# A second PSUM bank for the exponents, one instead of two for the convolved projections, and a new order of calls

### Which function is being tuned?

```python
xn = layernorm over channels (x)
zxbcdt = einsum('bchw,dc->bdhw', xn, in_proj_w)
z, xBC, dt = zxbcdt[:, :512], zxbcdt[:, 512:1152], zxbcdt[:, 1152:]
xBC = silu(depthwise 3x3 convolution of xBC + conv_b)
xs, Bm, Cm = xBC[..., :512], xBC[..., 512:576], xBC[..., 576:]   # 8 heads of 64
dt = softplus(dt + dt_bias);  A = -exp(A_log)
y = chunked scan: Ldec = exp(Acs[q] - Acs[s]) where s <= q
    Y_diag = (C.B * Ldec) @ (xs*dt);  Y_off = C @ state * exp(Acs)
    state  = decayed state + B @ (decayed xs*dt)
y = (y + D * xs) * silu(z)
y = y * rsqrt(mean(y*y) + 1e-5) * rms_w
out = x + einsum('bld,cd->blc', y, out_proj_w)
```

### Which lines change?

`u_ps` goes from two banks to one and `d_ps` from one to two (bank `j` for half `j` of the heads). The waits follow: a projection into `u_ps` waits for the last tap of the block before, and `exponents` for the `masked` two before it. The lists of calls of all five engines are reordered, and SyncE's list runs one step longer. The operations themselves and their numbers are the same.

```diff
-        u_ps = bank("u_ps", 2)
-        a_ps, m_ps, d_ps, t_ps, y_ps, s_ps = (bank(n) for n in ("a_ps", "m_ps", "d_ps", "t_ps", "y_ps", "s_ps"))
+        u_ps, d_ps = bank("u_ps", 1), bank("d_ps", 2)
+        a_ps, m_ps, t_ps, y_ps, s_ps = (bank(n) for n in ("a_ps", "m_ps", "t_ps", "y_ps", "s_ps"))
...
 # project_u
-                        before, q = (t, m - 2) if m >= 2 else (t - 1, m + 1)
+                        before, q = (t, m - 1) if m >= 1 else (t - 1, len(VT) - 1)
                         pe.wait_ge(sem["conv_step"], count("conv_step", before, NT * q + NT - 1))
-                        dst = u_ps[:, u_bank(t, m), :]
+                        dst = u_ps[:, 0, :]
...
 # exponents (exps and masked: d_ps[:, 0, :] becomes d_ps[:, j, :] too)
-                pe.wait_ge(sem["m_ready"], count("m_ready", n, 2 * k + j - 1))
-                pe.matmul(d_ps[:, 0, :], sum_s[0:SROWS, n.j % 2, tok],
+                pe.wait_ge(sem["m_ready"], count("m_ready", n, 2 * k + j - 2))
+                pe.matmul(d_ps[:, j, :], sum_s[0:SROWS, n.j % 2, tok],
```

More of the change, by code:

```diff
@@ L103, in unrolled @@
 def unrolled(body):
-    for j in range(FIRST - 1, LAST + 6):
+    for j in range(FIRST - 1, LAST + 7):
         body(At(j, 0))
@@ L262, in per_head @@
             return ap.unsqueeze(2).to_broadcast([P, h, w])
-        def u_bank(t, m):
-            return (3 * t.j + m) % 2
         A_USES = (("z", -2, 1, "z_ready", 1), ("z", -2, 3, "z_ready", 3), ("u", 0, 3, "tap_made", NT - 1),
@@ L346, in step @@
             def step(t):
+                place(t - 4, 0)
+                load_residual(t - 5)
+                place_last(t - 3, 1)
+                store(t - 5)
+                place(t - 4, 1)
+                place_last(t - 3, 2)
                 turn_y(t - 4, 3)
-                place_last(t - 3, 1)
+                place_last(t - 3, 0)
+                place(t - 4, 2)
+                turn_y(t - 3, 0)
                 turn_y(t - 3, 1)
+                load(t - 3)
                 turn_y(t - 3, 2)
[L351 to L359, removed]
             unrolled(step)
@@ L549, in step @@
             def step(t):
+                off(t - 1, 3)
+                g_and_b(t - 1, 3)
+                exponents(t - 1, 3, 0)
+                mean(t - 1)
+                exponents(t - 1, 3, 1)
+                diag(t - 1, 3)
                 x_turn(t - 1, 3)
                 project_u(t - 1, 4)
-                exponents(t - 1, 3, 1)
+                state(t - 1, 3)
+                exponents(t, 0, 0)
+                project_out(t - 1, 0)
+                exponents(t, 0, 1)
                 x_turn(t, 0)
-                project_out(t - 1, 0)
-                exponents(t, 0, 0)
+                g_and_b(t, 0)
+                off(t, 0)
+                var(t - 1)
+                state(t, 0)
                 project_u(t, 0)
-                var(t - 1)
-                off(t, 0)
-                g_and_b(t, 0)
                 project_out(t - 1, 1)
-                exponents(t, 0, 1)
                 diag(t, 0)
-                state(t, 0)
                 project_z(t, 0)
-                project_u(t, 1)
                 project_z(t, 1)
@@ L568, in step @@
                 project_z(t, 2)
+                project_u(t, 1)
                 project_z(t, 3)
-                exponents(t, 1, 0)
-                g_and_b(t, 1)
                 x_turn(t, 1)
                 diag(t, 1)
+                project_u(t, 3)
+                g_and_b(t, 1)
                 project_dt(t)
+                exponents(t, 1, 0)
                 state(t, 1)
-                x_turn(t, 2)
                 exponents(t, 1, 1)
-                project_u(t, 3)
+                decays(t)
                 g_and_b(t, 2)
                 off(t, 2)
-                decays(t)
                 exponents(t, 2, 0)
+                x_turn(t, 2)
                 state(t, 2)
@@ L585, in step @@
                 exponents(t, 2, 1)
-                g_and_b(t, 3)
                 project_u(t, 2)
[L588 to L592, removed]
             steps(pe, step)
@@ L664, in exps @@
                     act.wait_ge(sem["d_done"], count("d_done", n, 2 * k + j))
-                    act.activation(d_ps[:, 0, :], d_ps[:, 0, :], ACT.Exp).then_inc(sem["e_ready"], 1)
+                    act.activation(d_ps[:, j, :], d_ps[:, j, :], ACT.Exp).then_inc(sem["e_ready"], 1)
             def square_y(t, c):
@@ L769, in step @@
             def step(t):
-                taps(t - 1, 5, 7)
+                normalise(t - 1, 1)
+                taps(t - 1, 4, 5)
+                y_upper(t - 1, 1)
+                exps(t - 1, 2, 1)
+                taps(t - 1, 5, 6)
+                normalise(t - 1, 2)
+                y_upper(t - 1, 2)
+                taps(t - 1, 6, 9)
+                softplus(t - 1)
+                exps(t - 1, 3, 0)
+                exps(t - 1, 3, 1)
                 split_mid(t - 1)
-                taps(t - 1, 7, 8)
-                exps(t - 1, 3, 0)
-                taps(t - 1, 8, 9)
                 square_y(t - 1, 3)
                 square(t - 1)
[L777 to L780, removed]
+                taps(t - 1, 9, 12)
+                exps(t, 0, 0)
+                taps(t - 1, 12, 13)
                 square_y(t, 0)
                 taps(t - 1, 13, 14)
-                exps(t, 0, 0)
                 rms_of(t, 0)
+                exps(t, 0, 1)
                 rstd_of(t - 1)
-                taps(t - 1, 14, 17)
+                taps(t - 1, 14, 15)
                 normalise(t, -1)
-                taps(t - 1, 17, 18)
+                taps(t - 1, 15, 16)
                 y_upper(t, -1)
-                exps(t, 0, 1)
+                taps(t - 1, 16, 18)
                 silu_x(t)
@@ L793, in step @@
                 silu_z(t, 0)
+                silu_z(t, 1)
                 y_upper(t, 0)
-                silu_z(t, 1)
-                silu_bc(t)
+                xn_upper(t)
                 silu_z(t, 2)
                 silu_z(t, 3)
+                silu_bc(t)
                 to_exp(t)
+                square_y(t, 1)
+                taps(t, 0, 2)
                 exps(t, 1, 0)
-                square_y(t, 1)
-                xn_upper(t)
                 exps(t, 1, 1)
-                taps(t, 0, 1)
+                taps(t, 2, 3)
                 square_y(t, 2)
-                taps(t, 1, 2)
+                taps(t, 3, 4)
+                decays(t)
                 rms_of(t, 2)
                 exps(t, 2, 0)
[L809 to L817, removed]
             steps(act, step)
@@ L933, in masked @@
                         dve.wait_ge(sem["ydiag_done"], count("ydiag_done", n, k - 2))
-                    dve.scalar_tensor_tensor(em[:, k % 2, 4 * j:4 * j + 4, :], heads(d_ps[:, 0, :], h=4), 1.0,
+                    dve.scalar_tensor_tensor(em[:, k % 2, 4 * j:4 * j + 4, :], heads(d_ps[:, j, :], h=4), 1.0,
                                              gm[:, k % 2, :].unsqueeze(1).to_broadcast([P, 4, P]),
@@ L993, in convolve @@
                     (u0, u1), (o0, o1) = shifted(dx_)
-                    src = u_ps[:, u_bank(t, m), :].rearrange("p (r w) -> p r w", r=ROWS)
+                    src = u_ps[:, 0, :].rearrange("p (r w) -> p r w", r=ROWS)
                     if i == 0:
@@ L1012, in step @@
             def step(t):
+                off_scale(t - 1, 2)
+                x_tokens(t - 1, 2)
+                convolve(t - 1, 17, 18)
+                new_state(t - 1, 2)
+                masked(t - 1, 2, 0)
+                split_rest(t - 1)
+                sum_y(t - 1, 2)
                 y_rest(t - 1, 1)
-                sum_y(t - 1, 2)
-                small(t - 1, 3)
                 masked(t - 1, 2, 1)
-                split_rest(t - 1)
-                convolve(t - 1, 16, 17)
+                convolve(t - 1, 18, 19)
@@ L1019, in step @@
                 off_scale(t - 1, 3)
                 y_rest(t - 1, 2)
-                convolve(t - 1, 17, 19)
+                convolve(t - 1, 19, 20)
+                small(t - 1, 3)
                 center(t - 1)
+                convolve(t - 1, 20, 22)
                 masked(t - 1, 3, 0)
+                sum_y(t - 1, 3)
+                convolve(t - 1, 22, 23)
                 x_tokens(t - 1, 3)
-                sum_y(t - 1, 3)
-                convolve(t - 1, 19, 20)
+                masked(t - 1, 3, 1)
@@ L1027, in step @@
+                convolve(t - 1, 23, 24)
                 new_state(t - 1, 3)
-                convolve(t - 1, 20, 21)
-                masked(t - 1, 3, 1)
-                convolve(t - 1, 21, 22)
+                convolve(t - 1, 24, 25)
                 finish(t - 1, 0)
-                convolve(t - 1, 22, 24)
+                convolve(t - 1, 25, 26)
+                small(t, 0)
+                convolve(t - 1, 26, 27)
                 x_tokens(t, 0)
-                convolve(t - 1, 24, 25)
-                small(t, 0)
+                masked(t, 0, 0)
@@ L1036, in step @@
+                new_state(t, 0)
                 off_scale(t, 0)
```

(58 more changed lines are left out.)

### What did one profiled run look like?

One profiled execution on the slowest core, in us unless ns is written; L12 is line 12 of the kernel. 1 busy time (PEld: TensorE's weight loads), 2 busy tenths in 40 slices (PEclk: granted clock), 3 DMA queues, 4 the chain that ended last, 5 costly groups with the idle time before them and its releaser, 6 DMA issues. The chain is left out here.

```text
span 2695.9 us, 74727 instructions
## 1 busy us (share of the span) xinstructions
PE 2557.1 (95%) x24067; PEld 1621.6 (60%) x24067; DVE 2485.5 (92%) x4308; ACT 2401.0 (89%) x4456; POOL 2438.5 (90%) x2346
## 2 busy tenths in 40 slices
PE   2699999999999999999999999999999999999997
PEld 0356666566665666656666666665666566665664
DVE  5799999999998999989999899998999999999984
ACT  2799999899998999989999899998999899999984
POOL 3899999899999999989999899998999899999972
PEclk9799999999999999999999999999999999999999
DMA  1022322222322322322322232322322222322223
GB/s 57 25 50 65 65 73 73 66 66 66 74 64 67 63 75 71 75 59 65 73 65 73 56 75 66 79 59 66 73 66 73 66 65 67 79 58 65 65 57 72
DMA packets 349010, 178.00 MB, mean 66 GB/s; under 512 B 299168, under 2 KB 299168, under 8 KB 348448
## 3 DMA queue, kind: packets, MB, share of 16 engines
q1 hardware_dynamic: 348576, 172.76, 27.1%
HBM read 68.86 MB, written 33.55 MB: 38 GB/s over the span
## 5 line engine op out<-in xcount | busy, mean ns | idle before, releaser
L1199 POOL TENSOR_TENSOR acc<-acc,pr 128x504 f32<-128x504 f32 (+4 forms) x1104 | 1228.6, 1116 | 72.7 <-ACT pr L765 22.4
L1009 DVE SCALAR_TENSOR_TENSOR acc<-u_ps,cw_sb,acc 128x504 f32<-128x504 f32 (+5 forms) x1656 | 1139.3, 694 | 8.3
L765 ACT ACTIVATE pr<-a_ps,cw_sb 128x504 f32<-128x504 f32 (+2 forms) x1024 | 656.5, 670 | 42.8 <-POOL acc L1199 35.0
L526 PE MATMUL y_ps<-skip_w,xs 128*64 128x128 f32 x4096 | 412.3, 278 | 4.7 <-DVE yb L944 4.7
L530 PE MATMUL y_ps<-xdt,em 128*64 128x64 f32 x8192 | 413.5, 221 | 0.0
L1115 POOL TENSOR_TENSOR yb<-yb,z 128x512 f32<-128x512 f32 x256 | 325.9, 1273 | 96.8 <-DVE yb L951 96.6
L530 PEld LDWEIGHTS y_ps<-xdt,em 128*64 128x64 f32 x8192 | 380.4, 138 | 0.0
L456 PE MATMUL m_ps<-ynt,wo_sb 128*128 128x512 f16 x1536 | 355.9, 382 | 13.4 <-issue 12.5
L935 DVE SCALAR_TENSOR_TENSOR em<-d_ps,gm_btok 128x512 f32<-128x512 f32 x512 | 349.7, 683 | 17.3 <-ACT d_ps L665 17.3
L665 ACT ACTIVATE d_ps<-d_ps 128x512 f32<-128x512 f32 x512 | 300.8, 587 | 34.5 <-PE d_ps L471 28.9
L403 PE MATMUL u_ps<-xn,w_sb 128*128 128x512 f16 x1152 | 284.8, 384 | 3.4 <-DVE acc L1009 1.8
(11 more groups left out here) (134 smaller groups left out, 5050.1 us busy)
## 6 DMA issues: line engine op xcount, KB each, us to landing
xb<-in_x SPq DMA_DIRECT2D x64, 512.0 KB, 4.1
xr<-in_x SPq DMA_DIRECT2D x64, 512.0 KB, 4.0
out<-xr SPq DMA_DIRECT2D x64, 512.0 KB, 3.3
sum_s<-pieces SPq DMA_DIRECT2D x768, 2.0 KB
sum_q<-pieces SPq DMA_DIRECT2D x384, 4.0 KB, 1.9
ynt<-yh SPq DMA_TRANSPOSE x256, 3.2
z<-in_w_in SPq DMA_DIRECT2D x1, 1160.0 KB, 5.2
z<-in_w_out SPq DMA_DIRECT2D x1, 512.0 KB, 5.9
```

Source lines behind the costliest of these rows:

```text
L526: pe.matmul(y_ps[q:q + P // 2, 0, j * P:(j + 1) * P], xs[:, n.j % 2, j, k * P + q:k * P + q + P // 2], skip_w[:, j, :], start=True, stop=F ...
L765: last = act.activation(pr[:, add % NPR, r:r + nr, u0:u1], src[:, r:r + nr, u0:u1], ACT.Copy, scale=w)
L1009: last = dve.scalar_tensor_tensor(dst, src[:, r:r + nr, u0:u1], w, dst, ALU.mult, ALU.add)
L1199: last = pool.tensor_tensor(dst, dst, pr[:, q % NPR, r:r + nr, u0:u1], ALU.add)
```

### What were the times without the change?

| | |
|---|---|
| time, median of 3 | 2694.41 us (2693.18 to 2699.35) |
| the profiled execution | 2697.69 us, its span 2695.9 us |
| mean granted TensorE clock | 0.988 |
| busy: TensorE | 2557.1 us, 95% |
| busy: VectorE | 2485.5 us, 92% |
| busy: GpSimd | 2438.5 us, 90% |
| busy: ScalarE | 2401.0 us, 89% |
| DMA queue of SyncE, share of 16 engines' span | 27.1% |

### Faster or slower?

The edit cost 2.2% of the run time.

The kernel got slower: 2754.95 us, median of 4 (2750.90 to 2756.68), against 2693.80 us of the kernel before on the same chip (2690.29 to 2699.35). The ratio is 1.0223, 95% interval 1.0202 to 1.0244. The profiled span is 2752.4 us at a mean granted clock of 0.988, the same as before. TensorE's busy time rose only from 2557.1 to 2577.3 us and VectorE's from 2485.5 to 2521.0 us.

What follows compares the result with a forecast made beforehand. The prediction took TensorE and VectorE together to bound the steady stretch, with GpSimd close. It summed 2694 - 28 (waits removed) + 19 (single convolution bank) = 2685 us, range 2650 to 2735.

Steps and rivals of the forecast that it cites:

- the sum: Whole kernel: 2694 us before, -28 us for waits removed, +19 us for the single convolution bank, giving 2685 us.
- The second exponent bank and the new order: VectorE's waits for the exponential and output projection: about a third comes off the end, -28 us.
- VectorE's 83 us of two waits: VectorE's waits before the change: 65.5 us for the output projection and 17.3 us for the exponential.
- The single bank: Convolution block changeovers: TensorE writes only after the previous block's last tap; charged 0.3 us a group, +19 us.
- The rival: Second convolution block: 1.5 us stall a group, half stays, 48 us, 2714 us; slower by over 0.2% had chance 0.40.

### Why was the prediction wrong?

The main cause of the measured +2.23% (2693.8 to 2754.95 us) is the reordering of SyncE's list, and in it two loads of 512 KB each, that of the residual and that of the next x; the PSUM banks are not it. With both loads moved to a place where the queue waits anyway, and the banks and all compute orders of the change kept, the kernel took 2697.22 us, a ratio of 1.0031. By ratios, with the residual load moved first: 1.23% of the 2.23% goes with the residual load, 0.69% with the load of the next x, and 0.31% stays with the banks, the compute order and the rest of SyncE's list together.

The mechanism of the larger part: SyncE issues its transfers in the order of its list. The changed list puts a group's residual load behind the last turn of the same group (the transfer that transposes the group's last `yh` for the output projection) and five small placement transfers. In the group followed, the load landed 10.2 us after the turn was issued, and VectorE's `finish` (it adds the residual to the output projection) started as it landed; `finish` waited for it 58 times in 64 groups, 67.4 us in all. The kernel before had issued it a whole group ahead and never waited. The Trainium skill, "DMA: Bandwidth & Descriptors", section "Anatomy of one DMA — SWDGE (gpsimd) path", says that DMA engines do not wait on semaphores and that a transfer's wait happens on the sequencer that issues it, before dispatch; the section is on transfers issued by GpSimd, and the trace agrees for SyncE, as the load was issued at 1340.28 us, behind the turn, which had waited for `yh` until 1334.1 us. The proof from the other side: the kernel before, with nothing but this load put one group later, took 2790.88 us (ratio 1.0348).

The smaller part: the load of x stood right ahead of the last turn, and the output projection waits for that turn. Taking it away too cut the time from 2715.17 to 2697.22 us and the wait of TensorE's matmuls before the projection from 25.4 to 13.0 us, of which 10.2 us is one wait at the end, where the pipeline runs dry. The Trainium skill, "DMA: Bandwidth & Descriptors", section "Queues, rings and completion order", says that each DMA engine consumes the descriptors of a ring in order, which would put the turn behind the load; the changed kernel agrees (with both loads ahead of the last turn, the slowest landing of a turn went from 5.7 to 7.5 us and the time to 2816.74 us). In the kernel before, with its residual load already late, the x load ahead of the last turn cost 0.3% and TensorE did not wait more, so the size is not general.

Step by step:

- What changes the time. "No instruction is added or taken away; only waits and order change" is true of the counts, but the sum then weighed the order on TensorE and VectorE alone. **This is the step that failed:** it put the reordering of SyncE's list at nothing without a reason. In its place the runs showed two terms there, 1.23% for the residual load and 0.69% for the load of x, together 1.92% of the 2.23%, some 52 us. The term could have been asked for as: how long before its use does each load go out, before and after (for the residual 41.5 us, against 4.0 us).
- The second exponent bank and the new order would take waits away, and a third of VectorE's 83 us of two waits would come off the end, -28 us. The waits did fall, and the -28 us is not borne out as the term stood. For the bank, VectorE's wait for the exponential fell from 17.3 to 4.7 us, TensorE's for the product from 8.2 to 0.9 us, ScalarE's from 28.9 to 20.2 us. For the order, the wait of `finish` for the projection fell from 65.5 to 17.6 us, and it stayed low, at 18.9 us, with both loads moved, where `finish` waits for no load (18.2 us of that lies behind 2600 us). But with both loads moved VectorE's wait for the single bank was 42.6 us in place of 3.3, its busy time was 2517.5 us in place of 2485.5, and banks and order together stand at +0.31%, some +8 us, where -28 + 19 = -9 us was forecast. In the profiled executions that was a start 9.5 us longer and 52 later groups 10.1 us shorter, so what the sum of -9 us left out may be the start. As single times of one kernel spread over some 10 us, this split is an indication and no more.
- The single bank would cost 0.3 us a group, 19 us: between 250 and 2600 us of the changed kernel VectorE waited only 2.4 us for it. With both loads moved it is 16.9 us there, near the forecast in size, so the late load had hidden it; that it costs as much time is not shown. The start was left out: 25.7 us of VectorE's waits and 22.6 us of TensorE's, in six waits of up to 7.1 us, fall into the first 250 us with both loads moved (3.3 and 1.8 us in the kernel before).
- The rival, a stall of 1.5 us in each group at the second block and 2714 us: not seen. Between 250 and 2600 us the longest wait of VectorE for that bank was 0.4 us, and 0.7 us with both loads moved. The kernel did get slower, as the rival said, but for another reason.
- The range, up to 2735 us, held only costs on the compute engines; 2754.95 us lies outside.

Two later expectations failed as well. Putting the residual load of the changed kernel right ahead of the last turn was to give the time back and made it 2816.74 us. Putting it behind the five placement transfers in the kernel before was to cost 10 to 60 us and cost nothing that can be measured (ratio 1.0012, 0.9997 to 1.0027): it went out 4.2 us after the store in place of 3.2 us, and it is for the next group, some 41 us on.

Left open: what the two banks are worth by themselves, apart from the new compute order. No run separated them; together, with the rest of SyncE's list, they are worth +0.31% (0.21% to 0.40%). Open too is why VectorE's busy time rose by 32 us over the same instructions.

### What carries over to other kernels?

In a pipeline where an in-order queue issues small and large transfers, read a reordered issue list by which group each call serves, not by its position: for every load, write down the lead over its use before and after. A load whose lead shrinks from a group to its own landing time becomes a wait of nearly every group (58 waits in 64 groups here). Move a large load into a stretch where the queue waits anyway, and not right ahead of a transfer that the busiest engine waits for: in the changed kernel the residual load there cost more (2816.74 us) than being late did (2754.95 us). And where a view sums the idle time of weight loads and matmuls, take the matmuls' alone.

### What did the runs show of the hardware?

On TensorE, some short waits were followed by a slow stretch. In the kernel with the residual load right ahead of the last turn, TensorE had in one group been busy 5.20 of 5.20 us at a granted clock of 1.00, idled 2.2 us, and its next 4.4 us ran at a mean of 0.61, so that twelve matmuls took 4.44 us in place of 2.75 us. Of the 50 such waits between 250 and 2600 us, 12 were followed by a slow projection, of 4.05 us or more; these waits lasted 1.8 to 2.7 us. The length of the wait alone does not decide it, as this row of the same kernel shows:

```profile
1035.86 2.75 PE L453 MATMUL m_ps<-ynt,wo_sb 128*128 128x512 f16 x12 [2.35 <-issue]
```

In the changed kernel the 22 waits at this place, of 0.85 us at most, were all followed by the full pace. Over the whole span the mean granted clock was 0.981 against 0.988; an estimate from these and the spans (2816.6 and 2752.4 us) is some 20 us of full clock lost more, of the 62 us that this kernel took longer than the changed one. The Trainium skill, "TensorE: Matmul & The Clock Gate", Part 1, says that the clock gate follows how busy the engine has recently been; the trace agrees in that the slow projections stand behind waits.

Nearly the same delay of one load cost differently by the order around it: 1.23% in the changed kernel and 3.48% in the kernel before, where `finish` waited 67.4 and 146.5 us for it. In the kernel before, 146.5 us of wait went with a rise of 92 us (2790.88 less 2698.73, the kernel before in that comparison), about two thirds.
